# A decoder layer on 8 cores: the own chunk's WKV recurrence tiled by token blocks of all channels instead of by pairs of channel tiles

### What is the reference?

```python
def attn(x):                                   # x is already normalized
    xs = jnp.pad(x, ((0, 0), (1, 0), (0, 0)))[:, :-1, :]
    k = (x * tm_k + xs * (1 - tm_k)) @ Wk.T    # the same for v
    r = sigmoid((x * tm_r + xs * (1 - tm_r)) @ Wr.T)
    # scan over tokens, per channel: aa, bb and the running maximum pp
    #   q = max(pp, k + u); out = (e^(pp-q) aa + e^(k+u-q) v) / (e^(pp-q) bb + e^(k+u-q))
    #   pp' = max(pp - exp(w), k); aa' = e^(pp-pp') aa + e^(k-pp') v; bb' likewise without v
    wkv = scan(k, v)
    return (r * (layernorm(wkv) * ln_g + ln_b)) @ Wo.T

x = x + attn(layernorm(x))
x = x + wkv2(w, u, k=layernorm(x), v=ctx)
z = layernorm(x)
x = x + ((silu(z @ gate.T * gate_s) * (z @ up.T * up_s)) @ down.T) * down_s
```

### What was edited?

The own chunk's `k`, `v`, the maximum scan, the two state scans and the division are worked in parts of 128 tokens with all four channel tiles, as `r` and what follows already were. Block n's tiles lie where the prefix's pair n had its own, so `pinit` waits until that pair is ended; the states go from block 0 to block 1 by `carry`, the maximum by `pkeep`. The own second norm, its row transposes and its return are by block too, and the rows of the second, third and fourth norm of the own chunk all go to the two `rbefore` tiles. All four order lists are new; the number of `warm` steps goes from 56 to 47.

```diff
 PE_STEPS
-        warm21.0 warm22.0 warm23.0 k1.0 k0.0 v1.0 v0.0 zin0.1 zin1.1 r0.0 r1.0 k0.1 k1.1 wkvrows0.0 v0.1
-        v1.1 return1.0 return0.0 res3_0.0 res3_1.0 r0.1 wo1.0 wo0.0 wkvrows0.1 r1.1 return1.1 return0.1
-        keys1.0 keys0.0 res3_0.1 warm24.0 wo0.1 base0.1 res3_1.1 warm25.0 warm26.0 keys0.1 base1.1 wo1.1
-        flag0.1 warm27.0 ... warm43.0 y0.1 keys1.1 warm44.0 ... warm48.0 zffn0.1 warm49.0 ... warm53.0 up5.1 ...
+        warm21.0 warm22.0 warm23.0 k0.0 k1.0 v0.0 v1.0 zin1.1 zin0.1 r1.0 r0.0 k0.1 wkvrows0.0 k1.1 v0.1
+        return0.0 return1.0 res3_0.0 v1.1 res3_1.0 wo0.0 wo1.0 wkvrows0.1 r0.1 return0.1 wkvrows1.1 keys0.0
+        res3_0.1 keys1.0 wo0.1 base0.1 base1.1 return1.1 keys0.1 r1.1 res3_1.1 warm24.0 warm25.0 wo1.1
+        warm26.0 ... warm30.0 y0.1 flag0.1 warm31.0 ... warm36.0 keys1.1 zffn0.1 warm37.0 ... warm41.0 up4.1 ...
 DVE_STEPS (own recurrence)
-        ... pinit1.1 mixv1.1 pinit0.1 pmax0.1 gap0.1
-        mixv0.1 args0.1 pmax1.1 stat5.0 gap1.1 stat4.0 args1.1 aggr2.0 nv0.1 nmr2.0 den0.1 num0.1 nv1.1
-        rw0.0 part0.1 rw1.0 num1.1 den1.1 part1.1 sq0.1 sq1.1 stat7.0 fin0.1 fin1.1 stat6.0 aggr3.0 stat5.1
-        stat4.1 nmr3.0 aggr2.1 nmr2.1 norm2.1 xfront1.0 rw0.1 xin1.0 xkeep1.0 xfront0.0 stat6.1 aggr6.1
-        norm6.1 rw1.1 xin0.0 xkeep0.0 xinit0.1 xin0.1 xscan0.1 weighmax0.1 xfirst0.1 xpart0.1 stat7.1
+        ... mixv0.1 fin0.0 sq1.0 pinit0.1 fin1.0 pmax0.1 stat5.0 gap0.1 stat4.0 mixv1.1
+        aggr2.0 pkeep0.1 args0.1 carry0.0 pinit1.1 nmr2.0 carry1.0 pmax1.1 gap1.1 den0.1 nv0.1 args1.1
+        num0.1 rw1.0 carry0.1 rw0.0 part0.1 den1.1 nv1.1 sq0.1 num1.1 fin0.1 part1.1 stat6.0 stat7.0 aggr3.0
+        stat4.1 aggr4.1 nmr3.0 sq1.1 norm4.1 fin1.1 stat5.1 rw0.1 xfront1.0 xfront0.0 aggr5.1 nmr5.1 xin1.0
+        xin0.0 stat6.1 aggr6.1 xkeep0.0 xkeep1.0 xinit0.1 norm6.1 xin0.1 xscan0.1 xfirst0.1 rw1.1 xpart0.1
+        xsq0.1 xinit1.1 xfin0.1 stat7.1 weighmax0.1 aggr7.1 stat8.1 general0.1 nmr7.1 aggr8.1 norm8.1 xin1.1
 ACT_STEPS (around the second recurrence)
-        rec1.1 tanh0.1 weigh4.1 weigh5.1 weigh6.1 bnorm3.0 anorm2.1 anorm3.0 rwa1.1 rwa0.1 xexp1.0 weigh7.1
-        weigh8.1 weigh9.1 tanh1.1 xexp0.0 xexp0.1 weigh10.1 weigh11.1 xln0.1 xrec0.1 anorm7.1 xexp1.1
+        weigh5.1 ln1.1 rec1.1 bnorm3.0 anorm3.0 tanh0.1 rwa0.1 weigh6.1 xexp1.0 xexp0.0 weigh7.1 anorm5.1
+        weigh8.1 xexp0.1 weigh9.1 rwa1.1 tanh1.1 xln0.1 xrec0.1 weigh10.1 weigh11.1 anorm7.1 xexp1.1
```

```diff
+        def part_view(flat, at, b, lead):
+            kept = (2, T + 1) if b == PREFIX else (C, P + 1)
+            size = lead * kept[0] * kept[1]
+            return flat[:, at:at + size].rearrange("p (k c t) -> p k c t", k=lead, c=kept[0])
+
+        slot = [[part_view(slots_flat, n * 4 * C * (P + 1), b, 4) for n in range(TB)] for b in range(CHUNKS)]
...
+        def part_channels(b, n):
+            return (2 * n, 2 * n + 1) if b == PREFIX else range(C)
+        def part_tokens(b, n):
+            return slice(1, T + 1) if b == PREFIX else slice(1 + n * P, 1 + (n + 1) * P)
+        def part_width(b):
+            return T if b == PREFIX else P
...
         def by_block(norm, b):
-            return b == OWN and norm >= 3
+            return b == OWN and norm >= 2
...
+        def normed(n, b, t):
+            if by_block(n, b):
+                return rbefore[t][:, :, :].rearrange("p j t -> p (j t)")
+            return (prefix_rows if n == 2 else z[b])[:, t, :]
...
+                elif name == "wkvrows" and b == OWN:
+                    need_drained(pe, b, name, n)
+                    after(pe, "fin", n, b)
+                    for c in range(C):
+                        last = pe.transpose(bank_of(b, name, n)[:, c * P:(c + 1) * P], zt[b][:, c, part_tokens(b, n)], ident[:, :])
+                    last.then_inc(done[name], 1)
...
                 elif name == "pinit":
...
-                        after(dve, "pkeep", n, PREFIX)
+                        for p in range(PAIRS):
+                            after(dve, "pkeep", p, PREFIX)
+                        if n:
+                            after(dve, "pkeep", n - 1, b)
                         after(dve, "fin", n, PREFIX)
-                        dve.tensor_copy(col, max_carry[:, pair(n)].unsqueeze(2)).then_inc(done["pinit"], 1)
+                        after(dve, "num", n, PREFIX)
+                        dve.memset(fade[b][n][:, :, 0:1], 0.0)
+                        dve.tensor_copy(col, max_carry[:, :].unsqueeze(2)).then_inc(done["pinit"], 1)
...
                 elif name == "carry":
...
-                    dve.tensor_copy(slot[n][:, 0::2, :, 0:1], st[n][:, :, :, T:T + 1]).then_inc(done["carry"], 1)
+                    into = 0 if b == PREFIX else n + 1
+                    after(dve, "fin", into, PREFIX)
+                    channels = part_channels(b, n)
+                    dve.tensor_copy(slot[OWN][into][:, 0::2, channels[0]:channels[-1] + 1, 0:1], st[b][n][:, :, :, now.stop - 1:now.stop]).then_inc(done["carry"], 1)
```

More of the change, by code:

```diff
@@ L80, in decoder_layer @@
[L80 to L84, removed]
@@ L224, in after, with bank_uses @@
             eng.wait_ge(done[s], sum(kind(other) == s for other, _ in orders[f"{s}{n}"][:place + 1]))
-        def bank_uses(s):
+        def bank_uses(s, b):
             if kind(s) in ("k", "v", "r", "up", "res3_", "base", "flag", *TURNS):
                 return [(kind(s), number(s))]
-            if s == "wkvrows0":
-                return [("wkvrows", t) for t in range(TB)]
+            if kind(s) == "wkvrows":
+                return [("wkvrows", t) for t in range(TB)] if b == PREFIX else [("wkvrows", number(s))]
             return []
-        uses = [(u, b) for s, b in PE_STEPS for u in bank_uses(s) if not (u[0] in ("keys", "res3_") and b == OWN)]
-        next_use = {number(s): next(u for later, lb in PE_STEPS[i:] for v in bank_uses(later)[:1] for u in [(v, lb)] if u in uses)
+        uses = [(u, b) for s, b in PE_STEPS for u in bank_uses(s, b) if not (u[0] in ("keys", "res3_") and b == OWN)]
+        next_use = {number(s): next(u for later, lb in PE_STEPS[i:] for v in bank_uses(later, lb)[:1] for u in [(v, lb)] if u in uses)
                     for i, (s, b) in enumerate(PE_STEPS) if kind(s) == "warm"}
@@ L244, in bank_of, with parted @@
             return bank[uses.index(((s, n), b)) % NB]
+        def part_channels(b, n):
[4 more added lines that the diff above has]
+            return T if b == PREFIX else P
+        def parted(b, s, n):
+            return paired(b, s, n) if b == PREFIX else block_bank(s, n)
         def paired(b, s, n):
@@ L454, in _, with turn_rows @@
             pe.wait_ge(ident_done, 2)
-            def turn_rows(b, s, p, src):
+            def turn_rows(b, s, p, norm):
                 need_drained(pe, b, s, p)
@@ L461, in turn_rows @@
                     for t in range(TB):
-                        last = pe.transpose(paired(b, s, p)[:, j, t * P:(t + 1) * P], src[:, t, c * P:(c + 1) * P], ident[:, :])
+                        last = pe.transpose(paired(b, s, p)[:, j, t * P:(t + 1) * P], normed(norm, b, t)[:, c * P:(c + 1) * P], ident[:, :])
                 last.then_inc(done[s], 1)
@@ L492, in step @@
                         after(pe, turn, m, b)
-                        if name == "zffn":
+                        if name in ("return", "zffn"):
                             need_drained(pe, b, name, n)
                         for c in range(C):
-                            rows = normed(norm, b)[:, n, c * P:(c + 1) * P]
-                            if name == "zffn":
+                            rows = normed(norm, b, n)[:, c * P:(c + 1) * P]
+                            if name in ("return", "zffn"):
                                 last = pe.transpose(block_bank(name, n)[:, c, :], rows, ident[:, :])
@@ L506, in step @@
                             after(pe, turn, m, b)
-                        turn_rows(b, name, n, normed(norm, b))
+                        turn_rows(b, name, n, norm)
                 elif name == "base":
@@ L632, in step @@
                 name, n = kind(s), number(s)
-                now = slice(1, T + 1)
+                now = slice(1, 1 + (T if name[:5] in ("share", "zown") else part_width(b)))
                 if name == "vecexp":
@@ L646, in step @@
                     after(act, "nmr", n, b)
-                    act.activation(normed(norm, b)[:, t, :], norm_rows(norm, b, t), ACT.Identity, scale=rstd[b][:, t:t + 1],
+                    if norm == 2 and b == OWN:
+                        for p in range(PAIRS):
+                            after(act, "mixr", p, b)
+                    act.activation(normed(norm, b, t), norm_rows(norm, b, t), ACT.Identity, scale=rstd[b][:, t:t + 1],
                                    bias=nmr[b][:, t:t + 1]).then_inc(done[name], 1)
@@ L668, in step @@
                     after(act, "r", n, b)
-                    for p in range(PAIRS):
+                    for p in range(PAIRS) if b == PREFIX else [n]:
```

(80 more changed lines are left out.)

111 lines of the change are left out of this document (57 added, 54 removed).

### Where does the old version spend its time?

One profiled execution on the slowest core, in us unless ns is written; L12 is line 12 of the kernel. 1 busy time (PEld: TensorE's weight loads), 2 busy tenths in 40 slices (PEclk: granted clock), 3 DMA queues, 4 the chain that ended last, 5 costly groups with the idle time before them and its releaser, 6 DMA issues.

```text
span 133.6 us, 2131 instructions; the slowest of 8 cores (131.2 to 133.6 us)
## 1 busy us (share of the span) xinstructions
PE 118.1 (88%) x682; PEld 97.4 (73%) x682; DVE 104.6 (78%) x236; ACT 93.6 (70%) x188; POOL 27.4 (20%) x42
## 2 busy tenths in 40 slices
PE   5949999999699998999989999967899899999900
PEld 5848888888587875944975443956899799998700
DVE  3487899999999997989826479875989875658740
ACT  3029468997997989999999989432299975567200
POOL 2016996077000059000250010101000100000000
PEclk9999999999999999999999999999999999999996
DMA  4899999957898998999999760000000000000030
GB/s 86 227 201 325 370 248 332 314 223 248 248 427 223 383 399 266 322 356 387 304 391 368 289 237 0 0 0 0 5 0 0 2 5 0 0 0 0 13 145 9
DMA packets 8972, 24.57 MB, mean 184 GB/s; under 512 B 1024, under 2 KB 2048, under 8 KB 8960
## 3 DMA queue, kind: packets, MB, share of 16 engines
q1 hardware_dynamic: 8960, 24.41, 54.5%
HBM read 15.24 MB, written 0.52 MB: 118 GB/s over the span
## 4 chain that ended last, share of the span: by engine, by line
PE 44%; DVE 21%; issue 18%; ACT 7%; DMA 3%; POOL 1%; POOLq 0%; DVEq 0%; SPq 0%
PE bank L472 8%; PE dacc L596 8%; PE bank L585 7%; PE bank L523 5%; PE bank L545 5%; DMA t_xres<-in_x 3%; DVE t_slots L922 3%; PE dacc L545 3%; ACT t_z L647 2%; DVE t_stats L878 2%; PE bank L462 2%; DVE t_states L1018 2%; PE bank L486 2%; ACT t_zt L720 1%; PE bank L581 1%
## 5 line engine op out<-in xcount | busy, mean ns | idle before, releaser
L415 POOL TENSOR_TENSOR t_rstd<-t_mv,t_minus_half 128x2 f32<-128x2 f32 (+1 forms) x9 | 5.7, 636 | 65.2 <-DVE t_mv L885 65.0
L486 PE MATMUL bank<-t_ident 128*128 128x128 f32 x112 | 15.7, 297 | 1.5 <-POOL t_minus_half L391 1.5
L486 PEld LDWEIGHTS bank<-t_ident 128*128 128x128 f32 x112 | 14.8, 211 | 2.8 <-POOL t_minus_half L391 1.5
L472 PE MATMUL bank<-t_mixk,t_wk 128*128 128x256 f32 x64 | 14.3, 381 | 1.2 <-DVE t_mixk L847 1.1
L472 PE MATMUL bank<-t_mixv,t_wv 128*128 128x256 f32 x64 | 14.2, 380 | 0.3 <-DVE t_mixv L847 0.3
L472 PEld LDWEIGHTS bank<-t_mixk,t_wk 128*128 128x128 f32 x64 | 12.0, 190 | 3.3 <-issue 1.7
L472 PEld LDWEIGHTS bank<-t_mixv,t_wv 128*128 128x128 f32 x64 | 12.1, 190 | 2.1 <-issue 0.5
L585 PE MATMUL bank<-t_z,t_gate 128*128 128x256 f32 x80 | 12.8, 281 | 0.4 <-DVE t_z L1047 0.4
L585 PE MATMUL bank<-t_z,t_up 128*128 128x256 f32 x80 | 12.6, 279 | 0.0
L585 PEld LDWEIGHTS bank<-t_z,t_gate 128*128 128x128 f32 x80 | 11.2, 188 | 1.1 <-issue 0.5
L756 ACT ACTIVATE t_wk<-bank 128x256 f32<-128x256 f32 x20 | 7.3, 379 | 6.4 <-PE bank L585 5.4
(11 more groups left out here) (156 smaller groups left out, 260.3 us busy)
## 6 DMA issues: line engine op xcount, KB each, us to landing
t_stage<-in_gate_t SPq DMA_DIRECT2D x4, 704.0 KB, 9.4
t_gate<-t_stage SPq DMA_DIRECT2D x4, 704.0 KB, 6.2
t_stage<-in_up_t SPq DMA_DIRECT2D x4, 704.0 KB, 7.1
t_up<-t_stage SPq DMA_DIRECT2D x4, 704.0 KB, 5.9
t_stage<-in_down_t SPq DMA_DIRECT2D x3, 768.0 KB, 7.6
t_down<-t_stage SPq DMA_DIRECT2D x3, 768.0 KB, 6.5
t_xres<-in_x SPq DMA_DIRECT2D x4, 256.0 KB, 7.8
t_wk<-in_wk_t SPq DMA_DIRECT2D x1, 1024.0 KB, 7.8
```

What stands on the lines that cost most here:

```text
L472: last = pe.matmul(paired(b, s, p)[:, j, :], w[:, k, c * P:(c + 1) * P], src[:, k, :], start=(k == 0), stop=(k == C - 1))
L486: pe.matmul(bank_of(ub, *u)[:, 0:P], ident[:, :], ident[:, :], start=True, stop=True).then_inc(done["warm"], 1)
```

### What were the times without the change?

| what | value |
|---|---|
| median of 3 runs (lowest, highest) | 135.31 us (135.12, 135.41) |
| the profiled execution, slowest core | 135.59 us, span 133.6 us |
| TensorE matmul busy | 118.1 us, 88% |
| VectorE busy | 104.6 us, 78% |
| ScalarE busy | 93.6 us, 70% |
| GpSimd busy | 27.4 us, 20% |
| granted TensorE clock over the span | 0.985 to 0.999 |

### What was expected?

The prediction took a waiting chain across engines, then a TensorE-full FFN, as the bound: a projection 3.2 to 3.7 us earlier, less 0.5 to 1 us of additions, left about 2.7 us; 135.31 - 2.7 = 132.6 us, range 131.2 to 134.7.

### What happened to the run time?

| | before | after |
|---|---|---|
| median (lowest, highest), 4 runs each | 135.36 us (135.12, 136.44) | 131.24 us (130.97, 131.63) |
| profiled execution, its slowest core's span | 135.59, 133.6 us | 130.97, 129.1 us |
| TensorE, VectorE, ScalarE, GpSimd busy | 118.1, 104.6, 93.6, 27.4 us | 118.4, 105.3, 94.6, 30.9 us |

What follows compares the result with a forecast made beforehand.

Steps and rivals of the forecast that it cites:

- first mechanism: Own recurrence: block 0 ends some 3 us before block 1; its rows, norm and return run while VectorE works on block 1.
- The gating waits for a chain that starts when both parts are divided: Own recurrence to first gating: rows turned, normed, turned back only after division ends at 64.0 us; gating at 71.46, 7.5 us.
- Block 0 ends some 3 us before block 1: Own recurrence after the change: block 0 was to finish some 3 us ahead of block 1.
- by that chain the gating could start near 66.5 us: First block's gating: with block 0's recurrence ending early, its start was to move from 71.46 to near 66.5 us.
- The projection starts 3.2 to 3.7 us earlier, since the receptance's 3.74 us go out of TensorE's way: First output projection, at 72.30 us: 3.2 to 3.7 us earlier, with the second receptance block (3.74 us) put behind it.
- The chain to `y` keeps its 16.5 us, small additions cost 0.5 to 1 us, and about 2.7 us are left: Projection to block 0's `y`: 16.5 us unchanged; extra instructions cost 0.5 to 1 us, leaving about 2.7 us gained.
- The term for the additions: Second norm statistics and power, more but shorter scans and activations, tiny copies: 0.5 to 1 us together, partly off the path.
- The 34 `warm` matmuls counted as waiting to be saved: TensorE ahead of `y`: 34 `warm` matmuls held 4.06 us, with 1.22 us idle on top, as waiting to be saved.
- The end should move with the start of the FFN: FFN after `y`: TensorE is full, 9.99 of 10 us, so the kernel's end moves as the FFN's start does.
- Block 1 comes late and the second half starves: Rival: second `y` stays near 101 us, FFN's second half starves, extra instructions remain, about 135.9 us; chance of slower 0.09.

### Why was the prediction right in direction and too small?

**The main cause.** The kernel went from 135.4 to 131.2 us for two reasons of about the same size. First, token blocks let block 0 of the own recurrence end 6.6 us ahead of block 1 (59.2 and 65.9 us, where both parts ended at 64.0 us), so that its rows, norm and return run beside block 1's recurrence, and the first output projection starts 3.2 us earlier; 1.9 us of that reach the last matmul. With that early end alone given up, a core at full clock ended its last matmul 2.7 us later. Second, the last output store no longer meets an instruction fetch, and lands 3.7 us earlier where the last matmul ends 1.9 us earlier: with the code behind TensorE's branch left out, and so the jump over it, the old kernel went from a median of 135.8 to 133.6 us, while the new one gained nothing (131.2 with the code, 131.6 us without). The distance between them shrank from 4.1 to 2.0 us. The forecast was 132.6 us, with 131.2 to 134.7 us as its range; the measured median lies on its lower edge, and the ratio of 0.969 on the 135.31 us it started from gives 131.1 us. Direction and first mechanism were right, the size of the gain was not.

**"The gating waits for a chain that starts when both parts are divided": right.** It started 7.5 us behind the division before, and 3.4 us earlier after (68.03 for 71.46 us in the profiled cores). In the old kernel with TensorE idle in the middle of that chain, the way from the division to the gating still took 7.5 us.

**"Block 0 ends some 3 us before block 1": too small, 6.6 us; "by that chain the gating could start near 66.5 us": too early, 68.0 us.** The chain's 7.5 us put block 0's end at 59.0 us, and it came at 59.2; block 1 ended at 65.9. What missed was the chain: from block 0's division to its gating it now takes 8.8 us instead of 7.5, since VectorE and ScalarE serve block 1 in between. Block 0's norm alone stood ready for 1.1 us behind a step of block 1, which waited for ScalarE and its passes over the FFN's weights.

**"The projection starts 3.2 to 3.7 us earlier, since the receptance's 3.74 us go out of TensorE's way": about right in size, 3.2 us.** With the receptance put back ahead of it in the new kernel the projection started 3.06 us later and the kernel took 135.0 us, of which some 1 us, by difference, goes with the longer filler in its place. But the reason was half the truth: with the receptance kept late and both blocks ending together, the projection was late by 2.6 us as well.

**"The chain to `y` keeps its 16.5 us, small additions cost 0.5 to 1 us, and about 2.7 us are left": 1.9 us were left at the last matmul.** The lead shrank from 3.18 us at the projection to 2.83 at `y`, 2.29 at the first `up` and 1.91 at the end. The term for the additions, 0.5 to 1 us, was mis-sized: 1.3 us of the lead were lost, 0.35 up to `y`, 0.54 from there to the first `up` and 0.38 in the FFN. Which instructions took them was not tried. The 34 `warm` matmuls counted as waiting to be saved were 17 steps with two records each; their 4.06 us were read rightly.

**"The end should move with the start of the FFN": the step that failed.** TensorE was almost full to the last matmul, as said (19.7 of the 20 us from 100 to 120 us before), but the end of the span is not the last matmul. Behind it lay 6.4 us in the profiled core before (127.26 to 133.6) and 4.0 after (125.13 to 129.1), and no term of the sum stood for that. Once TensorE has issued its FFN it jumps over the unused copy, and with this go two 16 KB fetches. Before, the second of them began within 0.4 us of the last store's first packet, lasted 1.1 to 1.9 us, and 8 of 128 packets, the share of one of 16 DMA engines, landed 1.1 to 2.3 us behind the rest, on every core of the old kernel. After, it began 0.8 to 1.6 us behind, and the last packets were late by 0.1 us. One core that ran the new program with both blocks ending together had the fetch at its store's start (0.06 us behind), and there they were 1.7 us late. The Trainium skill ("Runtime: NRT & Kernel Launch", Instruction fetch mechanics) says that instructions are fetched in 16 KiB blocks over DMA queues, and that a taken branch to a target outside the window has to fetch it; the traces agree, with 16 KB packets that vanish at 126 and 129 us once the code to be jumped over is gone. That late share differed from core to core, so the slowest core gained more (4.5 us) than the median one (3.8). That the fetch comes about 1 us later against the last matmul and the store is no part of the change's plan: this half of the gain is luck. Why it does so in the new program, which has 46 more matmul records, was not tried.

**"Block 1 comes late and the second half starves": did not happen.** The second `y` moved from 100.85 to 98.59 us, 2.3 us earlier, as the FFN's start did.

### What carries over to other kernels?

Where a recurrence over tokens is followed by a norm over channels, tile it by tokens with all channels in each block, and not by channels: the first block's latency chain then hides behind the second block's work, with not a microsecond of work saved (busy times even rose, by 0.3 us on TensorE to 3.5 us on GpSimd). Such a change needs the lists of all engines to agree: with the late receptance moved into the old kernel's lists without its partners, the kernel took 145.9 instead of 135.8 us, a fall of the clock included. And read the stretch behind the last matmul as a stage of its own: compare the wait for the last store with that store's undisturbed landing, and look in the DMA view for an instruction fetch beside it.

### What did the runs show of the hardware?

- A 16 KB instruction fetch that began within 0.5 us of a 256 KB store's first packet delayed 8 of its 128 packets by 0.9 to 2.3 us (25 cores), and the store is done when the last of them is; begun 0.8 us or more behind, it cost 0.1 to 0.3 us (23 cores). The wait for the store was 4.1 us with the fetch and 1.7 us without. That the 8 packets are those of one of 16 DMA engines is read from their number.
- The granted clock fell in the middle of the kernel: 3.85 us of idle TensorE in a row were followed by a clock of 0.57 (that is, mostly 1.2 instead of 2.4 GHz) over the next 4 us. With idle stretches of 0.60 to 2.05 us close together one core kept 1.00 and another fell to 0.57 from 72 to 76 us, and there a projection took 5.37 instead of 3.67 us. The Trainium skill ("TensorE: Matmul & The Clock Gate", Part 1) gives 1.2 GHz as the level after idling. The 0.57, near half of full speed, agrees. Why the two cores differ at the same idle stretches, no run here shows.
- A `warm` step on a 128 x 128 fp32 identity shows as two matmul records and takes 0.23 us (56 records in 6.42 us).
